# Which engine casts the K/V projection's input to bf16: VectorE or GpSimd

## The chip, the cores and the metric

The kernel runs on the eight NeuronCores of one Trainium2 chip. Each core works on two of the sixteen sequences and does not exchange anything with the others. The metric is the device time of the slowest core in microseconds (us). Engines are named as in the profile: PE is TensorE, DVE is VectorE, ACT is ScalarE, POOL is GpSimd, SP is SyncE, whose queue issues most of the DMAs.

## The reference, cut to what matters

One transformer layer: causal attention whose weights are a squared softplus instead of a softmax, layer norm, a feed-forward network with fake-quantised weights and a low-rank addition, layer norm.

```python
# x: (16, 2048, 1024), 16 heads of 64
qkv = jnp.einsum('btc,fc->btf', x, w_qkv)          # q, k, v
scores = jnp.einsum('bhqd,bhkd->bhqk', q, k) * 64 ** (-0.5)
p = jax.nn.softplus(scores) ** 2 * causal
attn = p / (jnp.sum(p, axis=-1, keepdims=True) + 1e-09)
out = jnp.einsum('bhqk,bhkd->bhqd', attn, v)       # heads joined again
x = _layernorm(x + jnp.einsum('bto,co->btc', out, w_proj) + b_proj)
h = gelu(qat_lora_linear(x, W_fc, b_fc, A_fc, B_fc))
x = _layernorm(x + qat_lora_linear(h, W_proj, b_proj, A_proj, B_proj))
```

The change concerns the first of these lines only, and there the parts k and v.

## The kernel before, in words

The program is written instruction by instruction: every engine has its own list, and semaphores order the lists among each other. `kb.op` appends an operation with its waits, `kb.dma` a DMA. Nothing is reordered later, so an instruction that waits holds up all that stand behind it on its engine. DVE, ACT and POOL also wait for their own last operation before each new one.

A core works through these stages:

- The weights of the attention part are loaded and cast to bf16 (`staged_cast`, L200): a DMA brings 128x512 f32 values into one of the two halves of the staging buffer `g_wstg`, and DVE casts them to their place.
- Then, for each of the two sequences (`s`), **the K/V stage** (L394 to L449): for each of four groups of 512 tokens (`tg`) the transposed input is loaded into `a_xT` as bf16 (call at L397, function `load_xT` at L280), PE makes K of it in eight groups of eight matmuls (L404), whose results DVE evacuates (L413), and then V in eight groups of eight (L425, evacuated at L434, with a column of ones added at L443).
- **The attention stage** (L453 to L682): for each of four blocks of 512 queries (`j`). The first block's Q is made from an `a_xT` loaded by `load_xT` (L456, L463). The Q of blocks 1 to 3 is made between the heads of the block before ("weave", L507), from an `a_xT` that `load_xT_pool` loads (L299, called at L501). A block ends with its output projection and four layer norms (`ln_and_store`, L316). In each, POOL squares (L337) and issues the store of the result to `x1scr` (L381), which waits for DVE's normalising operation (L373).
- The feed-forward part, with the quantisation of its weights, for all 4096 tokens.

`load_xT` and `load_xT_pool` do the same in eight steps of 128x512 values, one for each 128 of the 1024 channels (`cc`), and differ in the engine that casts:

```python
vx = kb.dma("sync", ... out=g_wstg[half], in_=d_xT[...],
            waits=[stg_state["free"][slot], (sPE, st["xT_rd"])] + ...)
vc = kb.op("vector", ... E.tensor_copy(a_xT[...], g_wstg[half]),   # L291
           waits=[vx], inc=sDV)
stg_state["free"][slot] = (sDV, vc)
```

`free[slot]` is the cast that last emptied this half, and `xT_rd` the last matmul that reads `a_xT`. There is one `a_xT`, so a load begins when the last V matmul of the group before is done. The halves alternate, so two transfers can be under way, and the third waits for the first cast.

Of the kernel before, what the change touches and what calls it, by code (L numbers as in the profile page):

```python
# [107 lines left out]
def build_program():  # L108
# [27 lines left out]
    with es:  # L136
# [4 lines left out]
        sPE = Sem(es, nc, "sPE")  # L141
        sDV = Sem(es, nc, "sDV")
# [55 lines left out]
        stg_state = {"free": [NONE, NONE]}  # L198
# [17 lines left out]
        with esA:  # L216
# [44 lines left out]
            for cc in range(CC):  # L261
# [5 lines left out]
            st = {  # L267
                "xT_rd": 0,
                "psA_free": [0, 0, 0, 0],
                "psO_free": 0,  # L270
                "psU_free": 0,
                "psBC_free": 0,
                "xf_free": [0, 0],
                "ln_busy": 0,
                "ln_busy_ac": 0,
# [4 lines left out]
            def load_xT(t0, extra_waits=(), tag="R1"):  # L280
                region(tag)
                last = 0
                for cc in range(CC):
                    slot = stg_state.setdefault("slot", 0)
                    stg_state["slot"] = 1 - slot
                    vx = kb.dma("sync", lambda E, cc=cc, slot=slot, t0=t0: E.dma_start(
                        out=g_wstg[:, slot * 512:(slot + 1) * 512],
                        in_=d_xT[cc * 128:(cc + 1) * 128, t0:t0 + 512]),
                        waits=[stg_state["free"][slot],
                               (sPE, st["xT_rd"])] + (list(extra_waits) if cc == 0 else []))  # L290
                    vc = kb.op("vector", lambda E, cc=cc, slot=slot: E.tensor_copy(  # L291
                        a_xT[:, cc * 512:(cc + 1) * 512],
                        g_wstg[:, slot * 512:(slot + 1) * 512]),
                        waits=[vx], inc=sDV)
                    stg_state["free"][slot] = (sDV, vc)
                    last = dve_fence(a_xT[:, cc * 512 + 511: cc * 512 + 512])
                return last

            def load_xT_pool(t0):  # L299
                last = 0  # L300
                for cc in range(CC):
                    slot = stg_state.setdefault("slot", 0)
                    stg_state["slot"] = 1 - slot
                    vx = kb.dma("sync", lambda E, cc=cc, slot=slot, t0=t0: E.dma_start(
                        out=g_wstg[:, slot * 512:(slot + 1) * 512],
                        in_=d_xT[cc * 128:(cc + 1) * 128, t0:t0 + 512]),
                        waits=[stg_state["free"][slot], (sPE, st["xT_rd"])])
                    vc = kb.op("gpsimd", lambda E, cc=cc, slot=slot: E.tensor_copy(
                        a_xT[:, cc * 512:(cc + 1) * 512],
                        g_wstg[:, slot * 512:(slot + 1) * 512]),  # L310
                        waits=[vx], inc=sPL)
                    stg_state["free"][slot] = (sPL, vc)
                    last = vc
                return (sPL, last)
# [75 lines left out]
            for s in range(SEQ):  # L390
                base = s * T
                kv_war = [(sPE, sPE.n)] if s > 0 else []
                region("R1")
                for tg in range(4):  # L394
                    w = kv_war if tg == 0 else []
                    xw = ([(sDV, wqkv_dv)] + consts_waits) if (s == 0 and tg == 0) else []
                    xtg_ready = load_xT(base + tg * 512, extra_waits=w + xw)  # L397
                    for kf in range(CC):
                        bank = kf % 4
                        w = [(sDV, xtg_ready), (sDV, st["psA_free"][bank])]  # L400
                        if s == 0 and tg == 0 and kf == 0:
                            w.append((sDV, wqkv_dv))
                        for cc in range(CC):
                            kb.op("tensor", lambda E, bank=bank, cc=cc, kf=kf: E.matmul(  # L404
                                psA[:, bank * 512:(bank + 1) * 512],
                                a_wqkv[:, cc * 3 * C + C + kf * 128: cc * 3 * C + C + (kf + 1) * 128],
                                a_xT[:, cc * 512:(cc + 1) * 512],
                                start=(cc == 0), stop=(cc == CC - 1)),
                                waits=(w if cc == 0 else []),
                                inc=(sPE if cc == CC - 1 else None))  # L410
                            if cc == 0:
                                w = []
                        vk = kb.op("vector", lambda E, bank=bank, kf=kf, tg=tg: E.tensor_copy(  # L413
                            a_K[:, kf * T + tg * 512: kf * T + (tg + 1) * 512],
                            psA[:, bank * 512:(bank + 1) * 512]),
                            waits=[(sPE, sPE.n)], inc=sDV)
                        st["psA_free"][bank] = vk
                        dve_fence(a_K[:, kf * T + (tg + 1) * 512 - 1: kf * T + (tg + 1) * 512])
                    for tc in range(4):
                        tch = tg * 4 + tc  # L420
                        for fh in range(2):
                            bank = (tc * 2 + fh) % 4
# [686 lines left out]
```

How the kernel before makes its waits and increments, by code:

```python
        def run(E, fn=fn, w=w, inc=inc, inck=inck):  # L77
            for (h, v) in w:
                if callable(v):
                    v = v()
                if v > 0:
                    E.wait_ge(h, v)
            inst = fn(E)
            if inc is not None:
                inst.then_inc(inc.h, inck)
# [22 lines left out]
def build_program():  # L108
# [936 lines left out]
                        stB["ln_busy_ac"] = st["ln_busy_ac"]  # L1045
                        stB["xo_free"] = st["xo_free"]
                        stB["sm_free"] = st["sm_free"]
                    stB["lnq"].append(epi)
            for epi_fn in stB["lnq"]:
                epi_fn()
            stB["lnq"] = []
            finals = [(s.h, s.n) for s in pOUT.sems]
            kb.raw("gpsimd", lambda E: [E.wait_ge(h, v) for (h, v) in finals if v > 0])
            kb.emit()
    return nc
```

## Time and profile before

| | |
|---|---|
| median of 2 runs | 5842.78 us (5841.59 to 5843.97) |
| profiled execution | 5849.38 us |
| its span, on core 3 (the slowest of 8, 5794.8 to 5847.8 us) | 5847.8 us |
| PE matmuls busy | 3359.3 us (57%) |
| DVE busy | 2012.8 us (34%) |
| ACT busy | 1832.2 us (31%) |
| POOL busy | 192.9 us (3%) |
| mean granted TensorE clock, core 3 | 0.671 |

The profile is that of one execution on its slowest core. Busy times of the engines overlap and their sum is not the span. A group's row gives the line, the engine, the operation, what it writes and reads, how often it ran, its busy time and the mean duration of one, and behind the second bar the idle time of the engine just ahead of it with what ended it. In the timeline a row is a start, a length and one or more merged instructions. The K/V stages lie from about 190 to 375 us and from 1814 to 1994 us, the attention stages between and after them, and the feed-forward part begins at about 3380 us.

### The profile page before, as it was taken

The page shows a single profiled execution, that of the slowest core. Times are in us where ns is not written, and L with a number is a line of the kernel's source. Part 1 is how long each engine was busy: PE and PEld are TensorE (multiplying, and loading weights), DVE is VectorE, ACT ScalarE, POOL GpSimd, SP SyncE. Part 2 cuts the span into 40 slices and gives each one's busy share as a digit, 9 for nine tenths or more (in the row PEclk, how much of TensorE's full clock was granted, in tenths as well). Part 3 has the DMA queues.
Part 4 walks back from the last instruction along what each step waited for, and adds up shares of the span by engine and source line. Part 5 has one row for each costly group of instructions (what it writes and reads, how often), then busy time and mean ns, then how long its engine had stood idle before and what let it go on. Part 6 is the DMA issues. An engine that isn't in the chain of part 4 may idle for free. (4 is left out here: it accounts for less than half of the span.)

```text
span 5847.8 us, 51500 instructions; the slowest of 8 cores (5794.8 to 5847.8 us)
## 1 busy us (share of the span) xinstructions
PE 3359.3 (57%) x12354; PEld 1147.3 (20%) x12354; DVE 2012.8 (34%) x3490; ACT 1832.2 (31%) x2257; POOL 192.9 (3%) x182
## 2 busy tenths in 40 slices
PE   0464555655665555556556620112489888897897
PEld 0121111111102211111110000000134344443443
DVE  2234333333333343333333345888810111101001
ACT  0005463655670053646556700000011111111111
POOL 0000101000000001010000000000000000000000
PEclk9975656555557766565555555555578898888877
DMA  3210101000001201010000035111100000000000
GB/s 78 83 55 14 48 9 48 6 7 33 5 6 52 66 13 49 9 47 7 7 32 6 6 119 159 56 55 55 54 29 15 21 24 15 29 15 29 15 15 15
DMA packets 91381, 205.94 MB, mean 35 GB/s; under 512 B 16823, under 2 KB 17080, under 8 KB 91100
## 3 DMA queue, kind: packets, MB, share of 16 engines
q1 hardware_dynamic: 81820, 169.09, 9.8%
q0 software_dynamic: 9280, 33.56, 1.4%
q8 instruction: 120, 1.97, 0.1%
q14 instruction: 161, 1.32, 0.1%
HBM read 168.79 MB, written 33.82 MB: 35 GB/s over the span
## 5 line engine op out<-in xcount | busy, mean ns | idle before, releaser
L550 DVE TENSOR_TENSOR a_p<-a_ph 128x1024 bf16<-128x1024 bf16 x640 | 445.1, 695 | 1316.1 <-ACT a_ph L547 1173.9
L978 PE MATMUL psA<-b_Wp,b_h 128*128 128x512 bf16 x2048 | 594.2, 417 | 412.4 <-DVE b_Wp L815 391.0
L542 ACT ACTIVATE a_tE<-psA 128x1024 f32<-128x1024 f32 x640 | 655.4, 1024 | 531.3 <-PE psA L532 500.6
L547 ACT ACTIVATE a_ph<-a_tE 128x1024 bf16<-128x1024 f32 x640 | 676.2, 1057 | 61.9 <-DVE a_p L550 2.8
L532 PE MATMUL psA<-a_Q,a_K 64*128 64x512 bf16 x1280 | 632.7, 595 | 2.2 <-DVE a_Q L473 2.2
L578 PE MATMUL psO<-a_p,a_V 128*65 128x512 bf16 x640 | 331.7, 621 | 523.3 <-DVE a_p L550 314.6
L578 PE MATMUL psU<-a_p,a_V 128*65 128x512 bf16 x640 | 313.0, 589 | 512.7 <-DVE a_p L550 273.6
L950 ACT ACTIVATE b_h<-psO,g_bfccol 128x256 bf16<-128x256 f32 x256 | 121.4, 474 | 1049.9 <-PE psO L942 1048.5
L1006 DVE TENSOR_SCALAR b_u<-psU 16x256 bf16<-16x256 f32 x16 | 6.6, 412 | 1134.0 <-PE psU L986 1134.0
L934 PE MATMUL psO<-b_X1T,b_Wfc 128*128 128x256 bf16 x2048 | 312.0, 303 | 89.2 <-DVE b_Wfc L815 76.6
L404 PE MATMUL psA<-a_xT,a_wqkv 128*128 128x512 bf16 x512 | 128.5, 418 | 331.0 <-DVE a_xT L291 331.0
L950 ACT ACTIVATE b_h<-psBC,g_bfccol 128x256 bf16<-128x256 f32 x256 | 121.4, 474 | 595.8 <-PE psBC L942 595.6
L934 PE MATMUL psBC<-b_X1T,b_Wfc 128*128 128x256 bf16 x2048 | 302.9, 297 | 0.0
L978 PEld LDWEIGHTS psA<-b_Wp,b_h 128*128 128x128 bf16 x2048 | 167.5, 102 | 637.8 <-issue 494.3
L561 DVE TENSOR_TENSOR a_p<-a_p,g_masks 128x512 bf16<-128x512 bf16 x512 | 219.9, 430 | 56.8 <-DVE a_p L550 3.6
L934 PEld LDWEIGHTS psO<-b_X1T,b_Wfc 128*128 128x128 bf16 x2048 | 196.9, 106 | 163.8 <-issue 103.6
L578 PEld LDWEIGHTS psO<-a_p,a_V 128*65 128x65 bf16 x640 | 60.4, 144 | 798.4 <-issue 798.4
L578 PEld LDWEIGHTS psU<-a_p,a_V 128*65 128x65 bf16 x640 | 64.3, 141 | 751.8 <-issue 747.0
L934 PEld LDWEIGHTS psBC<-b_X1T,b_Wfc 128*128 128x128 bf16 x2048 | 194.0, 105 | 66.8 <-issue 8.5
L365 ACT ACTIVATE g_sm<-g_sm 128x1 f32<-128x1 f32 x64 | 13.0, 203 | 534.9 <-DVE g_sm L361 534.7
L601 ACT ACTIVATE g_rec<-g_rec 1x512 f32<-1x512 f32 x128 | 80.4, 628 | 311.2 <-DVE g_rec L596 311.2
L532 PEld LDWEIGHTS psA<-a_Q,a_K 64*128 64x128 bf16 x1280 | 80.9, 105 | 494.7 <-issue 493.0
(97 smaller groups left out, 3023.6 us busy)
## 6 DMA issues: line engine op xcount, KB each, us to landing
g_wstg<-xT SPq DMA_DIRECT2D x128, 256.0 KB
a_xf<-x SPq DMA_DIRECT2D x32, 512.0 KB
g_bc<-recb SPq DMA_DIRECT2D x128, 128.0 KB
x1scr<-g_xo POOLq DMA_DIRECT2D x32, 512.0 KB, 4.5
b_ws<-wfcT SPq DMA_DIRECT2D x32, 512.0 KB
b_ws<-wpF SPq DMA_DIRECT2D x32, 512.0 KB
b_x1f<-x1scr SPq DMA_DIRECT2D x32, 512.0 KB
b_ws<-wfcT SPq DMA_DIRECT2D x64, 256.0 KB
```

The lines of the kernel that those rows point to most:

```text
L365: v7 = kb.op("scalar", lambda E: E.activation(g_sm[:, 5:6], g_sm[:, 4:5], AF.Ln), waits=[(sDV, v6f)], inc=sAC)
L404: kb.op("tensor", lambda E, bank=bank, cc=cc, kf=kf: E.matmul(psA[:, bank * 512:(bank + 1) * 512], a_wqkv[:, cc * 3 * C + C + kf * 128: cc ...
L532: kb.op("tensor", lambda E, r2=r2, kc=kc, pb=pb, kchunk=kchunk, pp=pp: E.matmul(psA[:, (2 * pp + r2) * 512:(2 * pp + r2 + 1) * 512], a_K[p ...
L542: ve = kb.op("scalar", lambda E, pp=pp: E.activation(a_tE[:, :], psA[:, pp * 1024:(pp + 1) * 1024], AF.Exp, scale=0.125), waits=[(sPE, sco ...
L547: vl = kb.op("scalar", lambda E: E.activation(a_ph[:, :], a_tE[:, :], AF.Ln, bias=1.0), waits=[(sDV, st.get("ph_sq", 0))], inc=sAC)
L550: vsq = kb.op("vector", lambda E, pp=pp: E.tensor_tensor(a_p2[:, pp * 1024:(pp + 1) * 1024], a_ph[:, :], a_ph[:, :], ALU.mult), waits=[(sA ...
L561: vsq = kb.op("vector", lambda E, pp=pp, r2=r2, r4=r4: E.tensor_tensor(a_p2[:, pp * 1024 + r2 * 512: pp * 1024 + (r2 + 1) * 512], a_p2[:, ...
L578: kb.op("tensor", lambda E, kc=kc, r2=r2, h=h, pp=pp, psAV=psAV: E.matmul(psAV[0:65, :], a_V[:, kc * (H * 65) + h * 65: kc * (H * 65) + (h ...
L601: vl1 = kb.op("scalar", lambda E: E.activation(g_rec[0:1, 512:1024], g_rec[0:1, 0:512], AF.Ln), waits=[(sDV, vr1)], inc=sAC)
L934: kb.op("tensor", lambda E, psF=psF, cc=cc, f=f: E.matmul(psF[:, 0:256], b_Wfc[:, cc * FF + f * 128: cc * FF + (f + 1) * 128], b_X1T[:, cc ...
L950: vg = kb.op("scalar", lambda E, psF=psF, pp=pp, f=f: E.activation(b_h[:, pp * 256:(pp + 1) * 256], psF[:, 0:256], AF.Gelu, bias=g_bfccol[ ...
L978: kb.op("tensor", lambda E, q=q, tc2=tc2, oh=oh, pp=pp, f=f: E.matmul(psA[:, q * 512:(q + 1) * 512], b_h[:, pp * 256 + tc2 * 128: pp * 256 ...
```

## The change

The K/V stage's call of `load_xT` becomes a call of `load_xT_pool`, which gets an argument for waits of its first DMA. So the eight casts of each of the 2 x 4 K/V loads are made by POOL and signalled on its semaphore `sPL`, for which the K matmuls now wait. The loads of the first query block keep `load_xT`. Lines behind the new one have a number higher by one in the changed kernel.

```diff
-            def load_xT_pool(t0):
+            def load_xT_pool(t0, extra_waits=()):
...
-                        waits=[stg_state["free"][slot], (sPE, st["xT_rd"])])
+                        waits=[stg_state["free"][slot], (sPE, st["xT_rd"])] +
+                              (list(extra_waits) if cc == 0 else []))
...
-                    xtg_ready = load_xT(base + tg * 512, extra_waits=w + xw)
+                    xtg_t = load_xT_pool(base + tg * 512, extra_waits=w + xw)
                     for kf in range(CC):
                         bank = kf % 4
-                        w = [(sDV, xtg_ready), (sDV, st["psA_free"][bank])]
+                        w = [xtg_t, (sDV, st["psA_free"][bank])]
```

On DVE, at the start of the first K/V stage of the kernel before, the casts of a load stand between those of the weights and the evacuations of K:

```order
L208 CAST a_wproj<-g_wstg 128x512 x16
L291 CAST a_xT<-g_wstg 128x512 x8
L413 CAST a_K<-psA 128x512 x8
L434 CAST a_V<-psA 128x8x64 x2
L443 COPY a_V<-g_ones 128x16
```

In the changed kernel the same place on DVE reads:

```order
L208 CAST a_wproj<-g_wstg 128x512 x16
L414 CAST a_K<-psA 128x512 x8
L435 CAST a_V<-psA 128x8x64 x2
L444 COPY a_V<-g_ones 128x16
L435 CAST a_V<-psA 128x8x64 x2
```

The eight casts are gone from between weights and evacuations, and likewise ahead of each of the seven other groups of tokens.

On POOL, where the second sequence begins in the kernel before, the last layer norms of the first sequence are followed by the eight casts of the first weave load of the second:

```order
L337 TENSOR_TENSOR g_xo<-g_pre 128x1024
L381 DMA x1scr<-g_xo 128x1024
L337 TENSOR_TENSOR g_xo<-g_pre 128x1024
L381 DMA x1scr<-g_xo 128x1024
L308 CAST a_xT<-g_wstg 128x512 x8
L337 TENSOR_TENSOR g_xo<-g_pre 128x1024
```

In the changed kernel the same place on POOL reads:

```order
L338 TENSOR_TENSOR g_xo<-g_pre 128x1024
L382 DMA x1scr<-g_xo 128x1024
L338 TENSOR_TENSOR g_xo<-g_pre 128x1024
L382 DMA x1scr<-g_xo 128x1024
L309 CAST a_xT<-g_wstg 128x512 x40
L338 TENSOR_TENSOR g_xo<-g_pre 128x1024
```

The 32 casts of the K/V stage have come ahead of the eight of the weave load, behind the issue of the last x1 store.

On PE, the first K matmuls of the kernel before with the semaphores that they wait for:

```order
L404 MATMUL psA<-a_xT,a_wqkv 128x512 [waits sDV]
L404 MATMUL psA<-a_xT,a_wqkv 128x512 x7
L404 MATMUL psA<-a_xT,a_wqkv 128x512 [waits sDV]
L404 MATMUL psA<-a_xT,a_wqkv 128x512 x7
L404 MATMUL psA<-a_xT,a_wqkv 128x512 [waits sDV]
```

In the changed kernel, the fourth and fifth group of eight (of the first four, only the first waits for `sDV` too):

```order
L405 MATMUL psA<-a_xT,a_wqkv 128x512 [waits sPL]
L405 MATMUL psA<-a_xT,a_wqkv 128x512 x7
L405 MATMUL psA<-a_xT,a_wqkv 128x512 [waits sPL,sDV]
L405 MATMUL psA<-a_xT,a_wqkv 128x512 x7
L405 MATMUL psA<-a_xT,a_wqkv 128x512 [waits sPL,sDV]
```

The order of the matmuls is the same; the wait for the load has gone from DVE's semaphore to POOL's.

## Rows read from the trace of the kernel before

**Rows 1.** Cores: median span and mean granted TensorE clock of each die.

```profile
die 0 (median of its cores): 5837.3 us, clock 0.672
die 1 (median of its cores): 5804.8 us, clock 0.678
```

**Rows 2.** Page, costliest groups: busy us, mean ns | idle us before, releaser.

```profile
L404 PE MATMUL psA<-a_xT,a_wqkv 128*128 128x512 bf16 x512 | 128.5, 418 | 331.0 <-DVE a_xT L291 331.0
```

**Rows 3.** Who waited for whom, 190 to 400 us: total us, times, longest.

```profile
PE psA L404 <- DVE a_xT L291: 255.1, 4, 205.7
```

**Rows 4.** Tile a_xT: count, duration ns min/median/max, first and last start us.

```profile
L291 DVE CAST a_xT<-g_wstg x80: 426/427/428, 193.3 to 2010.2; 128x512 bf16<-128x512 f32 x80
L308 POOL CAST a_xT<-g_wstg x48: 604/614/1160, 410.1 to 2580.4; 128x512 bf16<-128x512 f32 x48
```

**Rows 5.** Timeline, a load in K/V stage: start us, length us, operation [idle before <-releaser].

```profile
238.75 0.43 DVE L291 CAST a_xT<-g_wstg 128x512 bf16<-128x512 f32 x1 [1.44 <-DMA g_wstg<-xT]
239.45 0.43 DVE L291 CAST a_xT<-g_wstg 128x512 bf16<-128x512 f32 x1 [0.28 <-DMA g_wstg<-xT]
242.47 0.43 DVE L291 CAST a_xT<-g_wstg 128x512 bf16<-128x512 f32 x1 [2.59 <-DMA g_wstg<-xT]
...
250.32 0.43 DVE L291 CAST a_xT<-g_wstg 128x512 bf16<-128x512 f32 x1 [0.40 <-DMA g_wstg<-xT]
...
251.00 15.79 PE L404 MATMUL psA<-a_xT,a_wqkv 128*128 128x512 bf16 x64 [15.22 <-DVE a_xT L291]
...
254.74 0.69 DVE L413 CAST a_K<-psA 128x512 bf16<-128x512 f32 x1 [4.00 <-PE psA L404]
...
258.33 0.69 DVE L413 CAST a_K<-psA 128x512 bf16<-128x512 f32 x1 [1.03 <-PE psA L404]
```

**Rows 6.** SP's queue, that load: all eight transfers, and the third alone.

```profile
235.91 11.73 SPq L286 DMA_DIRECT2D g_wstg<-xT  x8
...
239.36 0.33 SPq L286 DMA_DIRECT2D g_wstg<-xT  x1
```

**Rows 7.** Windows, that load: PE, PEld, DVE, ACT, POOL busy, PEclk, DMA share, GB/s.

```profile
235.00:252.00 17.00, 1.78 (x7) 0.60 (x6) 4.31 (x10) 0.00 (x0) 0.00 (x0) 0.68 0.40 124
```

**Rows 8.** Timeline, start of the second sequence.

```profile
1813.75 0.81 DVE L373 TENSOR_SCALAR g_xo<-g_pre,g_sm 128x1024 f32<-128x1024 f32 x1 [1.30 <-ACT g_sm L368]
1814.67 0.96 DVE L291 CAST a_xT<-g_wstg 128x512 bf16<-128x512 f32 x2
1815.23 0.59 POOL L381 DMA_DIRECT2D x1scr<-g_xo  x1 [5.49 <-DVE a_xT L291]
...
1828.43 15.55 PE L404 MATMUL psA<-a_xT,a_wqkv 128*128 128x512 bf16 x64 [28.68 <-DVE a_xT L291]
```

**Rows 9.** GpSimd's loads in attention: SP's transfers, then GpSimd's casts, of two loads.

```profile
407.09 14.15 SPq L304 DMA_DIRECT2D g_wstg<-xT  x8
...
424.45 0.61 POOL L308 CAST a_xT<-g_wstg 128x512 bf16<-128x512 f32 x1 [2.15 <-DMA g_wstg<-xT]
...
2027.53 13.78 SPq L304 DMA_DIRECT2D g_wstg<-xT  x8
...
2031.26 1.07 SPq L304 DMA_DIRECT2D g_wstg<-xT  x2
...
2030.48 1.35 POOL L308 CAST a_xT<-g_wstg 128x512 bf16<-128x512 f32 x2 [214.66 <-DMA g_wstg<-xT]
...
2043.74 1.36 POOL L308 CAST a_xT<-g_wstg 128x512 bf16<-128x512 f32 x2 [2.94 <-DMA g_wstg<-xT]
```

**Rows 10.** Timeline, GpSimd's casts behind the issue of an x1 store.

```profile
633.32 0.59 POOL L381 DMA_DIRECT2D x1scr<-g_xo  x1 [5.13 <-DVE g_xo L373]
633.91 1.65 POOL L308 CAST a_xT<-g_wstg 128x512 bf16<-128x512 f32 x2
```

**Rows 11.** Timeline of PE, the next burst of K matmuls.

```profile
1873.49 16.90 PE L404 MATMUL psA<-a_xT,a_wqkv 128*128 128x512 bf16 x64 [15.70 <-DVE a_xT L291]
```

## The prediction

> **What bounds the kernel now.** I read the cores first. Core 3 is the slowest and belongs to the slower die, whose median is 32.5 us above the other's at a granted TensorE clock of 0.672 against 0.678 [rows 1]. The sum below is made against core 3's profiled execution, 5849.38 us, which holds a span of 5847.8 us and 1.6 us around it; the median of the runs shown is 5842.78 us, 6.6 us below it, and I carry the difference over to that median.
>
> Next I read the costliest groups for one that touches the change. The K/V projection's matmuls (L404) are busy for 128.5 us, and PE stood idle for 331.0 us before them, all of it put down to the DVE cast of L291 [rows 2]. That looks like a large prize, but the waits of that stage take most of it away: 205.7 us of it is one wait, from the program's start to the first matmul, in which the weights are loaded [rows 3]. Another 28.68 us is the wait at the start of the second sequence [rows 8]. The other six loads of xT leave 331.0 - 205.7 - 28.68 = 96.6 us, 16.1 us each. So PE really waits for each of these loads, and it will wait for whichever engine casts them.
>
> The tile's view says what one cast costs on each engine: 427 ns on DVE and 614 ns on GpSimd, for the same 128x512 form [rows 4]. GpSimd already makes 48 of them in the attention stage.
>
> The timeline then shows what a load is made of [rows 5]. The casts come in pairs, the first at 238.75 and 239.45, and the next pair begins at 242.47; the idle time between them is put down to the DMAs. The load has two staging halves, so each half goes round four times: transfer, cast, next transfer into the half just emptied. The SP queue issues the first transfer at 235.91 and its third at 239.36, 0.18 us behind the end of the first cast at 239.18 [rows 6]; its data is cast at 242.47, 3.1 us behind the issue. A round is thus 0.43 + 0.18 + 3.1 = 3.7 us, and four of them, with the lag of the second half, make the 14.84 us from 235.91 to 250.75. In that window the DMA engines are busy for 0.40 of the time [rows 7], so the load is bound by the latency of this circle and not by bandwidth. A longer cast lengthens the circle.
>
> **The change part by part.** *Removed from DVE:* 64 casts of 427 ns, 27.3 us of busy time. DVE is idle around them, and the next thing in its queue, the first evacuation of K, cannot run until PE has read the loaded tile. Worth nothing.
>
> *Added to GpSimd:* 64 casts of 614 ns. GpSimd has no other work in the K/V stage of the first sequence. Each is 0.187 us longer than the one removed. The path through one staging half holds four casts in a row, so a load grows by 4 x 0.187 = 0.75 us. Seven loads of this kind (four in the first sequence, three in the second) make 5.2 us. The second cast of a pair cannot start before the first is over: GpSimd's pair takes 1.36 us for two casts [rows 9], a spacing of about 0.75 us, and DVE's pair has a spacing of 0.70 [rows 5]. That adds 0.05 to 0.1 us once a load, some 0.5 us in all.
>
> *Semaphores from GpSimd instead of DVE.* The nearest row is the load of the attention stage: casts begin at 2030.48, so the first ends at 2031.09, and SP's second pair of transfers starts at 2031.26 [rows 9], 0.17 us later. DVE's own figure is 0.18 us [rows 6]. I take zero.
>
> *The landing seen by GpSimd.* From the first issue to the first cast it is 2.95 us there (2027.53 to 2030.48, rows 9) and 2.84 us on DVE. I take 0.1 us a load, 0.7 us.
>
> *What the whole load takes on GpSimd* bounds this from above. Two loads of before are cast by GpSimd with nothing of its own in their way: 407.09 to the last cast's end at 425.06, and 2027.53 to 2045.10, 17.97 and 17.57 us, mean 17.8 [rows 9]. A DVE load is 0.38 us shorter than PE's wait of 15.22 for it (251.00), so the six with a mean wait of 16.1 take 15.7 us. The difference, 2.1 us a load, is the upper end: 14.7 us for seven. The lower end is 0: rounds in which the other half's transfer is what delays. I stay near the cast's own 0.75 us, because those two loads share the DMA engines and SP's queue with attention's transfers.
>
> *The start of the second sequence.* Here the staged data is already there, and what the casts wait for is their place in their engine's queue. On DVE they stand behind the last layer norm's normalising operation, which ends at 1814.56, and the first two run from 1814.67 to 1815.63. On GpSimd they stand behind the issue of the x1 store, which itself waits for that operation and goes from 1815.23 to 1815.82 [rows 8]. A GpSimd pair behind such an issue starts at once (633.32 + 0.59 = 633.91) and took 1.65 us, but that was in attention, with DVE at work beside it; with DVE idle I take the 1.36 of the other pairs [rows 9, 10]. So the pair ends at 1817.18, 1.55 us later, and three more rounds add 0.56: 2.1 us. The bounds are 1.15 us (the issue alone, 1815.82 - 1814.67) and, with the pair of 1.65 us and rounds as long as the longer loads', 1.84 + 3/4 of 2.1 = 3.4 us. Nothing else waits in GpSimd's queue there: its next work is the weave load of the next query block.
>
> *The added wait of PE.* Each of the 64 K groups waits for GpSimd's semaphore as well as, in most, DVE's. Behind it stand the matmuls of the group. It is satisfied long before in all but the first of a load, and the groups of before, each of which has one wait, follow each other with evacuations 1.72 us apart, eight matmuls at 0.215 [rows 5]; a satisfied wait does not show. I take 0; the other bound is the 0.25 us from the end of a load's last cast (250.32 + 0.43 = 250.75) to PE's start at 251.00 [rows 5], which would give 56 x 0.25 = 14 us if PE paid it at each satisfied wait too, and it does not pay it now.
>
> The Trainium skill bears on two of these terms. Its page "GPSIMD Engine Reference", section "Engine selection", has one-input work on GpSimd at roughly line rate, against about twice as slow for two inputs. By that rule alone the cast term would be near nothing; the trace says 614 against 427 ns, and the measurement decides. Its page "SBUF — State Buffer", section "SBUF: two separate sides", says that VectorE in a two-port mode or with two SBUF inputs and GpSimd hold a shared port pair exclusively, and casts of up to 1160 ns in attention, where DVE works beside them, agree with such a lock [rows 4]. In the K/V stage DVE has then only PSUM evacuations and a 128x16 copy, ended before the first cast, so by that rule nothing is added there.
>
> **Sum:** 5.2 + 0.5 + 0.7 + 2.1 = 8.5 us; I round up to 10 for the lean of the upper end. 5849.4 + 10 = 5859.4 against the profiled execution, and 5842.8 + 10 = **5853 us** against the median. That is 0.17%. About 2% (117 us) is what a measurement of this kernel can tell from no change, and all the waits the change can touch (96.6 + 28.7 us) hardly exceed it.
>
> **The rivals.** *The longer load (5861 us).* If the 17.8 us of GpSimd's loads is GpSimd's own and not attention's traffic, seven loads at 2.1 and one at 3.4 us give 18.1 us: 5861. For it: both undisturbed GpSimd loads are longer than the mean DVE load. Against it: the semaphore and landing times above agree to 0.1 us between the engines. It would be right if a K/V load took over 17 us from issue to last cast.
>
> *Nothing (5843 us).* If the pairs are really paced by the two transfers sharing the 16 engines, a cast that ends later frees bandwidth for the other half, which lands sooner. For it: the lags inside a pair vary in before. Against it: the busy share of 0.40.
>
> *Not slower, by TensorE's clock (5837 us).* After each load PE's first eight matmuls run at the lower of its levels (the first K evacuation comes 3.7 us after the start, over 0.4 us a matmul) and later ones at 0.215 (0.69 + 1.03 = 1.72 us for eight) [rows 5]. When the step up comes varies: the 64 K matmuls take 15.55 us in one burst and 16.90 us in the next [rows 8, 11], 0.7 us to either side of the middle. If every load's shift brought the favourable case, eight bursts would gain 8 x 0.7 = 5.6 us. The granted clock of the die matters more: 0.006 of clock goes with 32.5 us [rows 1], so a rise of 0.0018 pays for the whole 10 us, and 0.003 gives 16 us, hence 5837. Longer idle stretches speak faintly for it; that two thirds of the time lies in stages which the change leaves alone speaks against.
>
> *The change does not do what it says.* GpSimd's order shows 40 casts in a row where 8 were, so this has no chance worth a number.
>
> **How the numbers follow.** Forecast 0.50, the longer load 0.22, nothing 0.12, the clock 0.14, and 0.02 for something unforeseen of larger size. The likeliest, 5853, is the prediction. The range goes from 5838 (most of the clock's case, nothing included) to 5873: the longer load's 5861, plus 5.6 us of unfavourable bursts, plus about 6 us, under half of the 14 us bound on PE's wait. None of the cases comes near 2% either way, so 0.96 is on within 2%, with 0.03 slower and 0.01 faster for the unforeseen.
>
> **What would show it.** Right: the K/V casts on GpSimd at about 614 ns, in pairs; PE's idle time before the K matmuls 336 to 345 us instead of 331.0, released by GpSimd; DVE's busy time down by 27 us and GpSimd's up by 39; six loads with a mean wait near 17 us; the first K matmul of the second sequence about 2.1 us later behind the last layer norm's normalising operation; the attention stages as long as before. Wrong: casts of another length with DVE idle, gaps between K groups on PE, waits of 18 us and more (the longer load), or attention and the feed-forward stage moving by more than the load stages do (the clock).

## The result and the profile after

| | kernel before | changed kernel |
|---|---|---|
| median, runs on the same chip | 5831.12 us (42 runs, 5811.45 to 5856.67) | 5845.81 us (43 runs, 5829.01 to 5883.29) |
| ratio of the times | | 1.003 (95%: 1.0019 to 1.0042) |
| profiled execution | 5849.38 us | 5836.41 us, span 5834.9 us on core 5 |
| DVE busy | 2012.8 us | 1985.5 us |
| POOL busy | 192.9 us | 232.0 us |

The change costs 0.30%, 17.5 us of 5831 (11 to 24.5); the medians differ by 14.7 us. That is within 2%, as forecast, and the median lies 7 us under the forecast of 5853. But the kernel before is itself faster in these runs than the 5842.78 from which the forecast started, so the size of the effect has to be read from the ratio: 17.5 us where 10 were forecast.

One execution is no measure of 10 us, as the cores of the profiled one show: this execution of the changed kernel has a shorter span than that of the kernel before, whose die 0 had a granted clock of 0.672 [rows 1].

```profile
core 4: 5814.2 us, clock 0.677
core 5: 5834.9 us, clock 0.676
...
die 0 (median of its cores): 5817.4 us, clock 0.675
die 1 (median of its cores): 5826.5 us, clock 0.676
```

In both kernels an execution now and then has a die at a lower granted clock, and one such die moves the time by more than the change does; so beside the ratio I use the **clean cores**: in each execution the mean span of the cores of every die whose four cores all had a granted clock of 0.673 or more, and of these the mean over all executions of a kernel (4 to 26 of them, standard errors of 0.5 to 3 us). The limit of 0.673 is my choice; with 0.672, 0.674 or 0.675 in its place the differences below move by under 2.5 us, but for one that moves by 3.4.

Page of the changed kernel, busy times, the costliest group that answers to [rows 2], and the wait that answers to [rows 3]:

```profile
PE 3333.2 (57%) x12354; PEld 1139.9 (20%) x12354; DVE 1985.5 (34%) x3426; ACT 1833.8 (31%) x2257; POOL 232.0 (4%) x246
...
L405 PE MATMUL psA<-a_xT,a_wqkv 128*128 128x512 bf16 x512 | 128.9, 419 | 340.0 <-POOL a_xT L309 340.0
```

```profile
PE psA L405 <- POOL a_xT L309: 260.5, 4, 208.2
```

DVE lost 27.3 us and POOL gained 39.1, as 64 casts of 427 and of 613 ns make. PE's idle time before the K matmuls rose from 331.0 to 340.0 us, and is put down to POOL. The casts keep their lengths in the K/V stage (tile `a_xT`; to compare with [rows 4]):

```profile
L309 POOL CAST a_xT<-g_wstg x112: 609/613/1147, 195.0 to 2592.8; 128x512 bf16<-128x512 f32 x112
L291 DVE CAST a_xT<-g_wstg x16: 426/427/428, 382.2 to 2023.4; 128x512 bf16<-128x512 f32 x16
```

The timeline of the load that answers to [rows 5, 6]:

```profile
238.43 12.62 SPq L304 DMA_DIRECT2D g_wstg<-xT  x8
...
241.53 1.36 POOL L309 CAST a_xT<-g_wstg 128x512 bf16<-128x512 f32 x2 [33.60 <-DMA g_wstg<-xT]
245.28 0.61 POOL L309 CAST a_xT<-g_wstg 128x512 bf16<-128x512 f32 x1 [2.40 <-DMA g_wstg<-xT]
246.11 0.61 POOL L309 CAST a_xT<-g_wstg 128x512 bf16<-128x512 f32 x1 [0.21 <-DMA g_wstg<-xT]
249.19 1.36 POOL L309 CAST a_xT<-g_wstg 128x512 bf16<-128x512 f32 x2 [2.47 <-DMA g_wstg<-xT]
252.92 0.61 POOL L309 CAST a_xT<-g_wstg 128x512 bf16<-128x512 f32 x1 [2.38 <-DMA g_wstg<-xT]
253.75 0.61 POOL L309 CAST a_xT<-g_wstg 128x512 bf16<-128x512 f32 x1 [0.21 <-DMA g_wstg<-xT]
...
254.61 7.73 PE L405 MATMUL psA<-a_xT,a_wqkv 128*128 128x512 bf16 x29 [16.32 <-POOL a_xT L309]
```

The circle is the same: pairs of casts, then a wait of some 2.4 us for the transfer that was issued when the half became free. From SP's first issue to the end of the last cast it is now 254.36 - 238.43 = 15.93 us, where it was 14.84. One load of one core scatters by more than the change, so the table takes PE's waits from all eight cores of each profile. The start of the second sequence, to compare with [rows 8]:

```profile
1817.68 0.81 DVE L374 TENSOR_SCALAR g_xo<-g_pre,g_sm 128x1024 f32<-128x1024 f32 x1 [0.94 <-ACT g_sm L369]
1819.15 0.59 POOL L382 DMA_DIRECT2D x1scr<-g_xo  x1 [5.13 <-DVE g_xo L374]
1819.75 1.37 POOL L309 CAST a_xT<-g_wstg 128x512 bf16<-128x512 f32 x2
1820.55 9.64 SPq L304 DMA_DIRECT2D g_wstg<-xT  x6
...
1833.89 2.72 PE L405 MATMUL psA<-a_xT,a_wqkv 128*128 128x512 bf16 x6 [28.73 <-POOL a_xT L309]
```

The two casts stand behind the issue of the x1 store and take 1.37 us. From the end of the normalising operation (1818.49) to PE's start it is 15.40 us; before it was 1828.43 - 1814.56 = 13.87.

All kernels that ran, in one table. The waits are means over the eight cores of one profile: PE's idle time before the K matmuls of the six ordinary loads, and the stretch from the last normalising operation to the first K matmul of the second sequence. They are left out for the last two kernels, whose first matmuls wait cast by cast. The last column is the mean span of the clean cores beside that of the kernel before, run between on the same chip. The three groups of runs were made on three chips, so the changed kernels are compared with the kernel before of their own row.

| kernel | a K/V load's wait | second sequence | ratio (95%) | clean cores, this / before |
|---|---|---|---|---|
| before | 16.09 | 14.13 | | |
| before again | 15.95 | 13.87 | 1.0013 (0.9978 to 1.0047) | 5796.7 / 5799.4 |
| changed | 16.98 | 15.61 | 1.003 (1.0019 to 1.0042) | |
| changed again | 16.91 | 15.96 | 1.0026 (0.9997 to 1.0056) | 5815.8 / 5799.4 |
| changed, third time | 16.98 | 15.86 | 1.0063 (1.0014 to 1.0112) | 5814.0 / 5800.9 |
| DVE, cast in two pieces | 17.35 | 15.31 | 1.001 (0.9981 to 1.0038) | 5810.0 / 5799.4 |
| GpSimd, cast made twice | 20.48 | 18.38 | 1.0114 (1.006 to 1.0167) | 5834.3 / 5799.4 |
| DVE casts, GpSimd work beside | 16.12 | 14.09 | 1.0009 (0.9978 to 1.0039) | 5803.8 / 5798.3 |
| delay of 10 us | 16.03 | 14.16 | 1.0027 (0.9996 to 1.0059) | 5808.3 / 5798.3 |
| delay of 25 us | 16.09 | 14.34 | 1.0052 (1.001 to 1.0093) | 5824.3 / 5798.3 |
| first two transfers early | 14.02 | 14.42 | 0.9996 (0.9962 to 1.0031) | 5797.5 / 5800.9 |
| eight staging places, DVE | | | 0.9807 (0.9759 to 0.9856) | 5672.7 / 5800.9 |
| eight staging places, GpSimd | | | 0.9846 (0.9803 to 0.9888) | 5691.7 / 5800.9 |

### The profile page after: what moved, and what is told of

It reads as the page before. It is cut to its first block and busy times, and to the rows that moved or that the text cites. A ratio compares the mean times of both kernels' runs of the same rounds, so it can differ in the third digit from the quotient of the medians.

```text
span 5834.9 us, 51500 instructions; the slowest of 8 cores (5812.4 to 5834.9 us)
## 1 busy us (share of the span) xinstructions
PE 3333.2 (57%) x12354; PEld 1139.9 (20%) x12354; DVE 1985.5 (34%) x3426; ACT 1833.8 (31%) x2257; POOL 232.0 (4%) x246
## 3 DMA queue, kind: packets, MB, share of 16 engines
q14 instruction: 162, 1.33, 0.1%
## 5 line engine op out<-in xcount | busy, mean ns | idle before, releaser
L979 PE MATMUL psA<-b_Wp,b_h 128*128 128x512 bf16 x2048 | 582.3, 411 | 413.1 <-DVE b_Wp L816 391.7
L405 PE MATMUL psA<-a_xT,a_wqkv 128*128 128x512 bf16 x512 | 128.9, 419 | 340.0 <-POOL a_xT L309 340.0
```

The costliest lines, as they stand in the source:

```text
L979: kb.op("tensor", lambda E, q=q, tc2=tc2, oh=oh, pp=pp, f=f: E.matmul(psA[:, q * 512:(q + 1) * 512], b_h[:, pp * 256 + tc2 * 128: pp * 256 ...
```

## The experiments

### The two kernels again

No edit; the kernel before, and the changed one twice.

> The kernel before, unchanged, run against itself: it shows how far two sets of runs of the same program differ, and gives a second profile of eight cores. Every theory expects a ratio within 0.2% of 1 and, as the mean of the eight cores, 16.1 us of PE idle time at each of the six ordinary K/V loads (before: 96.6 us for six).

> The changed kernel once more, on the same chip as the control. Theory A (each load is longer by four times the cast's extra 0.187 us and nothing else happens): about 0.9 us more idle time a load, 17.0 us instead of 16.1, some 7 us in all, ratio 1.001 to 1.002. Theory B (there is a second cost of about 10 us beside the loads, as 17.5 us were measured): the idle times as in A, but a ratio near 1.003 again, and the rest of the time in a stage that the loads do not touch.

> The changed kernel a third time. In the profiles so far its six ordinary K/V waits are 0.9 us longer each and the one at the second sequence 1.8 us from the last normalising operation, 8.3 us in all, while its timed runs lie 14.7 to 17.5 us above those of before (and dve_split's and pool_twice's cores that kept their clock lie above before's by about what their loads add). Theory A (8 to 9 us and the scatter of runs): a ratio of 1.001 to 1.002 here, and the stages before the first load and behind the attention as long as in before. Theory B (a second, real cost of 7 us): a ratio of 1.003 again and one stage outside the loads longer in this profile too, by some 4 us or more.

The waits repeat within 0.14 us a load and 0.35 us at the second sequence, and the clean cores of one kernel within 3 us. So the change is seen three times: 0.9 us more for each load, 1.8 us more at the second sequence, and 16.4 and 13.1 us on the clean cores (5815.8 - 5799.4, 5814.0 - 5800.9; standard errors 1.3 and 2.9).

### DVE with a longer cast

The kernel before, with each cast of a K/V load made as two of 128x256:

```diff
-                    vc = kb.op("vector", lambda E, cc=cc, slot=slot: E.tensor_copy(
...
+                    nsp = 2 if tag == "R1" else 1
+                    wd = 512 // nsp
+                    for hf in range(nsp):
+                        vc = kb.op("vector", lambda E, cc=cc, slot=slot, hf=hf, wd=wd: E.tensor_copy(
...
+                            waits=([vx] if hf == 0 else []), inc=sDV)
```

> The kernel before, with each K/V cast made by DVE in two pieces of 128x256, so that a cast takes about as long as GpSimd's or longer (estimate 0.65 to 0.75 us for both pieces) but nothing is on GpSimd. Theory A (the length of the cast is all): 0.9 to 1.3 us more idle time a load and 8 to 11 us in all, the same law as in the changed kernel. Theory C (it is GpSimd itself, its semaphore, its place in the queue, or DMAs that suffer from it): clearly less time than the changed kernel costs, at the same length of cast.

Timeline of a load, the last two pairs of rounds:

```profile
227.62 12.93 SPq L286 DMA_DIRECT2D g_wstg<-xT  x8
...
238.27 0.69 DVE L294 CAST a_xT<-g_wstg 128x256 bf16<-128x256 f32 x2 [2.38 <-DMA g_wstg<-xT]
239.36 0.69 DVE L294 CAST a_xT<-g_wstg 128x256 bf16<-128x256 f32 x2 [0.40 <-DMA g_wstg<-xT]
242.20 0.69 DVE L294 CAST a_xT<-g_wstg 128x256 bf16<-128x256 f32 x2 [2.15 <-DMA g_wstg<-xT]
243.55 0.69 DVE L294 CAST a_xT<-g_wstg 128x256 bf16<-128x256 f32 x2 [0.66 <-DMA g_wstg<-xT]
...
244.49 16.61 PE L407 MATMUL psA<-a_xT,a_wqkv 128*128 128x512 bf16 x64 [17.00 <-DVE a_xT L294]
```

A half is emptied after 0.69 us instead of 0.427, and a load's wait grows from 16.02 (the mean of the two profiles of the kernel before) to 17.35: 1.33 us for 0.263 of cast, 5.1 times. DVE does this with its own semaphore. So it is the length of the cast that costs, and the load shows no further cost of the engine that makes it. The whole sum is 7 x 1.33 for the loads and 15.31 - 14.00 = 1.3 for the second sequence, 10.6 us; the clean cores show 10.6 (standard error 1.3), while the ratio of 1.001 (0.9981 to 1.0038) is too coarse to tell. Here loads and total agree.

### GpSimd with a cast of twice the length

The changed kernel, each cast of a K/V load made twice:

```diff
-            def load_xT_pool(t0, extra_waits=()):
+            def load_xT_pool(t0, extra_waits=(), twice=0):
...
+                    for rp in range(1 + twice):
...
-                    xtg_t = load_xT_pool(base + tg * 512, extra_waits=w + xw)
+                    xtg_t = load_xT_pool(base + tg * 512, extra_waits=w + xw, twice=1)
```

> The changed kernel with each K/V cast made twice on GpSimd (the same values are written again), which lengthens a cast by about 0.75 us. Theory A: four rounds of 0.75 us, and 0.75 us once more for the second half's cast behind the first's: 3.0 to 3.8 us more idle time a load than the changed kernel, 24 to 30 us in all. Theory D (rounds are paced by the transfers, and a longer cast is partly hidden): clearly under 3 us a load. If the second cost of theory B grows with GpSimd's work, the total is well above 30 us while the idle times before the K matmuls are not.

```profile
232.88 15.96 SPq L304 DMA_DIRECT2D g_wstg<-xT  x8
...
245.37 1.36 POOL L310 CAST a_xT<-g_wstg 128x512 bf16<-128x512 f32 x2 [1.39 <-DMA g_wstg<-xT]
246.98 1.36 POOL L310 CAST a_xT<-g_wstg 128x512 bf16<-128x512 f32 x2 [0.25 <-DMA g_wstg<-xT]
249.95 1.36 POOL L310 CAST a_xT<-g_wstg 128x512 bf16<-128x512 f32 x2 [1.61 <-DMA g_wstg<-xT]
251.70 1.36 POOL L310 CAST a_xT<-g_wstg 128x512 bf16<-128x512 f32 x2 [0.39 <-DMA g_wstg<-xT]
...
253.31 8.86 PE L406 MATMUL psA<-a_xT,a_wqkv 128*128 128x512 bf16 x30 [20.56 <-POOL a_xT L310]
```

The cast grows by 0.75 us and the load by 20.48 - 16.96 = 3.52, 4.7 times. Three sizes of cast (0.187, 0.263 and 0.75 us longer) now give 5.0, 5.1 and 4.7 times their extra. That is what four rounds of a half would make, and once more the second cast of the last pair, which stands behind the first; hardly anything of an extra is hidden by the other half's transfer. With 7 x 4.46 for the loads (20.48 - 16.02) and 18.38 - 14.00 = 4.4 for the second sequence, the sum against the kernel before is 35.6 us; the clean cores show 34.9, from four executions.

### Does GpSimd's work beside DVE cost?

The kernel before, and in each of its K/V loads GpSimd makes a copy of 128x512 that nobody waits for:

```diff
+                    if tag == "R1":
+                        kb.op("gpsimd", lambda E: E.tensor_copy(
+                            g_xo[:, 0:512], g_masks[:, 0:512]),
+                            waits=[vx, st["xo_free"]] + consts_waits, inc=sPL)
```

> The kernel before (K/V casts on DVE), with 64 further GpSimd copies of 128x512 in the K/V stages, one beside each cast, for which nobody waits. Theory A (only the length of the circle of transfer and cast counts): K/V waits of 16.0 us as in before and no more time, ratio within 0.1% of 1. Theory C (GpSimd's work in this stage costs something itself, by its instructions, its port or its semaphores): 5 to 8 us more, in the loads or behind them.

```profile
230.39 0.43 DVE L291 CAST a_xT<-g_wstg 128x512 bf16<-128x512 f32 x1 [1.42 <-DMA g_wstg<-xT]
230.65 0.63 POOL L296 CAST g_xo<-g_masks 128x512 f32<-128x512 bf16 x1 [32.23 <-DMA g_wstg<-xT]
231.21 0.43 DVE L291 CAST a_xT<-g_wstg 128x512 bf16<-128x512 f32 x1 [0.40 <-DMA g_wstg<-xT]
```

In these rows both engines keep their lengths with an overlap of 0.17 us. Not every cast does. The tile's view of core 0 has 867 ns as the longest cast on DVE, where the kernel before has 428 [rows 4]:

```profile
L291 DVE CAST a_xT<-g_wstg x80: 426/427/867, 187.7 to 2019.0; 128x512 bf16<-128x512 f32 x80
```

On each core 60 of the 64 DVE casts overlap a GpSimd copy, and 8 to 12 of them take 0.45 to 0.87 us; the others take their 427 ns. That is too rare to show in the loads, which stay at 16.12.

The ratio's interval includes 1; the clean cores are 5.5 us longer (standard error 2.1; 3.4 with a limit of 0.675). In the profile some of this has a place that is not GpSimd's. Cores 0 and 1 need 138 to 139 us for the matmuls of the first K/V stage, the other six 119 to 120. Below is that stage, from the first K matmul to the start of the first query block's load, on core 0 and then core 2 (columns as in [rows 7]):

```profile
200.70:386.80 186.10, 137.76 (x512) 55.98 (x512) 57.03 (x102) 0.00 (x0) 15.71 (x25) 0.75 0.12 34
207.30:374.40 167.10, 118.22 (x502) 51.60 (x512) 57.14 (x102) 0.00 (x0) 15.70 (x25) 0.86 0.13 38
```

The same work has a granted clock of 0.75 on one core and of 0.86 on the other. The kernel before has this too, with no such copies: on its cores 0 and 1 the stage's matmuls take 141.5 and 139.6 us. So GpSimd's being busy is no cause that the waits show, and a small one that only the clean cores would show is neither shown nor excluded.

### Does the feed-forward part pay more than the shift?

A later start could cost more than itself, if the long stages behind it run worse for it. The kernel before, with DVE clearing a buffer between attention and the feed-forward part, which waits for the last of these operations (8, and in another kernel 20):

```diff
+            for _ in range(8):
+                dly = kb.op("vector", lambda E: E.memset(b_z[:, :], 0.0),
+                            waits=W["pe"] + W["ac"], inc=sDV)
+            W["dv"] = [(sDV, dly)]
```

> The kernel before, with eight dependent DVE memsets of 128x1024 f32 in a row between attention and the feed-forward part (estimate 5 to 9 us); nothing else is touched. It asks whether the time of later stages depends on when they begin: the 15 feed-forward tiles between the first and the last result of the rank-16 product take 1546 us in before on undisturbed cores, 1550 to 1552 in the changed kernel, 1557 in prefetch2's one undisturbed core. Theory E (TensorE's granted clock in the tiles depends on how the program's earlier stages lie): the tiles' time moves by several us against before, and the total does not move by the delay alone. Theory F (the tiles' time is scatter, or belongs to the kernels' other differences): the tiles take 1546 us and the total grows by the delay alone.

> As delay8 with twenty memsets (estimate 12 to 22 us). Theory E: a tiles' time that again differs from 1546 us, and not in proportion to the delay. Theory F: 1546 us, the total longer by the delay alone, 2.5 times that of delay8.

Tile `b_z` of the two: duration min/median/max, first and last start.

```profile
L705 DVE MEMSET b_z<- x8: 912/912/912, 3428.4 to 3437.2; 128x1024 f32 x8
```

```profile
L705 DVE MEMSET b_z<- x20: 912/912/912, 3425.9 to 3450.2; 128x1024 f32 x20
```

The delays are 3438.1 - 3428.4 = 9.7 and 3451.1 - 3425.9 = 25.2 us, each longer than estimated; the clean cores are longer by 10.0 and 26.0. A delay costs what it lasts, and the feed-forward tiles behind the shorter one take 1545.8 us, as the 1546 of the kernel before. This also shows that the clean cores resolve 10 us, and that the ratio alone (1.0027, interval from 0.9996) hardly does.

### The first two transfers early

The kernel before, with the wait for the last V matmul moved from the transfers to the cast, so that the two staging halves are filled while PE still reads the old `a_xT`:

```diff
-                        waits=[stg_state["free"][slot],
-                               (sPE, st["xT_rd"])] + (list(extra_waits) if cc == 0 else []))
+                        waits=[stg_state["free"][slot]] + (list(extra_waits) if cc == 0 else []))
...
-                        waits=[vx], inc=sDV)
+                        waits=[vx, (sPE, st["xT_rd"])], inc=sDV)
```

> The kernel before (DVE casts), where the wait for the last V matmul is moved from the transfers of load_xT to its casts, so that the first two transfers of a load run under the V matmuls. Theory A (a load is four rounds of transfer and cast in a row): the first transfer, 2.8 us, falls out of each of the six ordinary K/V loads and the two Q loads; 13.2 us of idle time a load instead of 16.0, 20 to 23 us less in all, ratio near 0.996. Theory D (the transfers' common bandwidth paces the load): less than that, about 1 us a load.

```profile
224.73 0.96 DVE L290 CAST a_xT<-g_wstg 128x512 bf16<-128x512 f32 x2
...
228.37 0.43 DVE L290 CAST a_xT<-g_wstg 128x512 bf16<-128x512 f32 x1 [2.69 <-DMA g_wstg<-xT]
228.99 0.43 DVE L290 CAST a_xT<-g_wstg 128x512 bf16<-128x512 f32 x1 [0.19 <-DVE a_xT L290]
...
237.16 3.15 PE L403 MATMUL psA<-a_xT,a_wqkv 128*128 128x512 bf16 x7 [14.06 <-DVE a_xT L290]
```

The first pair of casts needs no transfer any more (no idle time in its row), and three rounds of 3.7 us are left. PE's wait falls from 16.02 to 14.02 us, 2.0 us where 2.8 were expected, and that for the two loads of the first query block falls to 15.14 from 17.18 and 16.91. So eight loads should give 16 us. The clean cores show 3.4 and the ratio 0.9996, and the 20 to 23 us that were expected are missed. This is the converse of the changed kernel: a gain in the loads that the total does not have. I find differences in two places. One is the matmuls of both K/V stages, which take 134 to 139 us on four of the eight cores and 118 to 121 us on the others. The other is the fifteen feed-forward tiles (from the first to the last of the sixteen operations that write `b_u`, L1006 in the kernel before). Their windows on two cores (columns as in [rows 7]), first core 4 of the kernel before, then core 1 of this one:

```profile
4224.00:5768.00 1544.00, 1303.01 (x7080) 649.48 (x7199) 211.63 (x360) 277.81 (x570) 74.31 (x60) 0.88 0.06 21
```

```profile
4222.00:5824.00 1602.00, 1382.37 (x7200) 663.46 (x7200) 211.51 (x360) 278.30 (x570) 74.30 (x60) 0.83 0.06 20
```

The same fifteen tiles take 1544 us at a granted clock of 0.88 and 1602 at 0.83. Core 1 is one of the cores that the clean measure leaves out; on core 6, the only one of this profile with a granted clock of 0.673, they take 1556.6. Whether the early transfers have anything to do with either place, one profile can't say.

### Eight staging places

The kernel before, with the eight transfers of a K/V load or of the first query block's in eight places (the two halves of `g_wstg` and buffers that attention uses only later), none waiting for a cast of its own load, and the first group of matmuls waiting cast by cast:

```diff
+            stage = [(g_wstg, 0), (g_wstg, 512), (a_tE, 0), (a_tE, 512),
+                     (a_xf, 0), (a_xf, 512), (a_xf, 1024), (a_xf, 1536)]
...
+                    vs.append(kb.dma("sync", ... waits=[free[cc]] + ...
...
+                        waits=[vs[cc]] + ([(sPE, st["xT_rd"])] if cc == 0 else []), inc=SEM)
...
-                                waits=(w if cc == 0 else []),
+                                waits=(w if cc == 0 else []) + ([xtg[cc]] if kf == 0 else []),
```

> Casts on DVE, but all eight transfers of the K/V and Q loads go to eight staging places (the two halves of g_wstg, a_tE and a_xf, idle in this stage) and run under the V matmuls; only the first cast waits for the last V matmul, and the first group of matmuls waits cast by cast. Theory A: what is left of a load is eight casts in a row, 8 x 0.64 = 5.1 us, less the seven matmuls that run among them: some 4 us instead of 16, so about 12 us less at each of eight loads, 9 us at the second sequence and up to 13 at the first load: 100 to 120 us less, and up to 2 us more a load if TensorE then starts its bursts at the higher level: ratio 0.977 to 0.983.

> As stage8_dve with the casts of these loads on GpSimd. Casts stand in a row at 0.75 us instead of 0.64, eight in each of ten loads: theory A expects 0.9 to 1.0 us a load and 9 to 10 us in all above stage8_dve. A theory by which GpSimd costs the changed kernel a further 7 us wherever it casts expects 15 us or more.

Page and waits of the one with DVE, then its timeline at a K/V load:

```profile
L433 PE MATMUL psA<-a_xT,a_wqkv 128*128 128x512 bf16 x512 | 131.5, 404 | 231.6 <-DVE a_xT L319 231.1
```

```profile
231.99 0.95 DVE L319 CAST a_xT<-g_wstg 128x512 bf16<-128x512 f32 x2
...
232.56 0.38 PE L433 MATMUL psA<-a_xT,a_wqkv 128*128 128x512 bf16 x1 [2.20 <-DVE a_xT L319]
233.04 0.96 DVE L319 CAST a_xT<-a_tE 128x512 bf16<-128x512 f32 x2
...
234.15 15.26 PE L433 MATMUL psA<-a_xT,a_wqkv 128*128 128x512 bf16 x61 [0.15 <-DVE a_xT L319]
```

With nothing to wait for but the casts, PE is back 2.20 us after the last V matmul. Its idle time before the K matmuls falls by 331.0 - 231.6 = 99.4 us (the very first load among it, behind the weights), and before the Q matmuls from 32.6 to 6.0 on the cores of the two pages; the sum is 126.0, and the clean cores show 128.2, where 100 to 120 were expected. This version beats both kernels: 0.9807 (0.9759 to 0.9856) from six executions, a median of 5722.79 us.

The same with GpSimd's casts reaches 0.9846 and 5691.7 on the clean cores, 19.0 us behind DVE's. That is twice the 9 to 10 us expected for the casts, and the expectation took 15 us or more as the sign of a further cost of GpSimd. The profiles place most of it in the loads. A load's wait and its 64 K matmuls together take 20.63 us instead of 19.04, mean of six loads on eight cores; at the second sequence it is 37.81 instead of 33.76, and 20.55 instead of 19.25 for the first query block. The six, the one and the two make 9.5 + 4.1 + 2.6 = 16.2 us. So each load costs 1.6 us more where 0.9 to 1.0 was expected; why, these runs do not show.

## Why the prediction was right, and where not

**What bounds the load: right.** The circle of transfer, cast and next transfer is what PE waits for. Taking the circle away (eight places) takes the wait away, and lengthening the cast lengthens it. The prediction's count of it was loose: four rounds of 3.7 us already fill its 14.84 us, with nothing left for the lag of the second half. Over the 48 ordinary loads (six on each core) of the kernel before's first profile, from SP's first issue, it is 3.0 us to the first cast, three rounds of 3.62, 1.4 of lag in the last pair and the last cast of 0.43, 15.7 us in all.

**The cast, the second cast and the landing** were 0.75, 0.05 to 0.1 and 0.1 us a load, some 0.92 together; measured 16.96 - 16.02 = 0.94. Seven loads make 6.6 us, where 6.4 were forecast. Within them two terms were mis-sized, and that the sum came out is in part luck: five times 0.187 is 0.93 by itself, and the longer DVE cast, which has no other landing, follows the same factor. The landing's 0.1 is nothing: on the load shown the first cast comes 3.10 us behind the issue, against 2.84, but over 48 loads it is 3.02, 3.06 and 3.03 us in the three profiles of the changed kernel against 3.00 and 3.02. The second cast is worth more than 0.07: the lag within the last pair is 1.47 to 1.61 us, against 1.24 and 1.41 in the kernel before, about a fifth share of the cast's extra.

**The start of the second sequence:** forecast 2.1, measured 15.81 - 14.00 = 1.8 us (means of three and of two profiles). Its steps are in the rows: behind the x1 store's issue, at once, 1.37 us for the pair.

**PE's added wait: right at nothing.** The K matmuls are busy for 128.9 us against 128.5, with 419 ns against 418 [rows 2], and the wait of 0.25 us at a load's end is as before. The 14 us of the other bound are not there.

**The Trainium skill.** The page "GPSIMD Engine Reference", section "Engine selection", would have the cast term near nothing; the traces do not agree, with 613 against 427 ns in all profiles, and five times that difference in each load is all that the loads lose. The lock of the page "SBUF — State Buffer", section "SBUF: two separate sides", was rightly given no term here: the 512 K/V casts of each profile of the changed kernel take 609 to 623 ns. With GpSimd at work beside DVE's casts, the trace agrees with such a lock in part only: 8 to 12 casts a core are longer, up to 867 ns, and some 50 others that overlap a GpSimd copy are not.

**The sum: too small.** By the rows the terms make 6.6 + 1.8 = 8.4 us (forecast 8.5). The two loads of the first query block, which DVE still casts, come to 17.55, 17.73 and 18.04 us in the three profiles of the changed kernel, against 16.91 to 17.49 in the five profiles whose K/V loads are as before; that is about 1 us more for both, with no cause that I found. That makes 9.4. Timed were 16.4 and 13.1 us on the clean cores, and 17.5 (11 to 24.5) by the ratio. So 4 to 8 us of the effect stand in no load. The step that failed is the last one of the sum, "I round up to 10 for the lean of the upper end": it took the loads' delay for the whole effect, with 1.5 us for all else, and the runs show 4 to 8 us more than the loads. The median came out near 5853 all the same, because the kernel before was 11.7 us faster in these runs than where the forecast started (5831.12 against 5842.78) and the two errors are opposed; that is luck.

**What is still open** is these 4 to 8 us. Excluded are the later start as such (a delay costs what it lasts) and a longer cast as such (with DVE's own, and with GpSimd's at twice the length, loads and total agree to 1 us). A profile can be split into stages, and I compare the two profiles of the changed kernel in which all cores are clean with three profiles whose K/V loads are as before (the kernel before on its clean die, GpSimd work beside, delay of 10 us). Attention, from the first Q matmul to the last normalising operation, is as before: 1417.9 and 1416.7 us against 1417.9, 1415.5 and 1414.5 in the first sequence, 1417.0 and 1415.8 against 1416.9, 1416.1 and 1416.9 in the second. Two places are longer. The first K matmul starts at 206.6 and 204.1 us against 202.7, 201.0 and 199.5, of which the first load's own term is 0.9. But in the third profile of the changed kernel it starts at 197.9, and over all cores the two profiles of the kernel before differ by 4.5 us there (204.6 and 200.1). The fifteen feed-forward tiles take 1551.7 and 1550.3 us against 1546.2, 1546.8 and 1545.8, some 5 us, which would be most of the rest. They go with the granted clock of that stretch, as the windows of the kernel before, core 4, above and of the changed one, core 5, show:

```profile
4254.00:5808.00 1554.00, 1337.18 (x7200) 650.69 (x7200) 211.33 (x360) 278.77 (x570) 74.31 (x60) 0.87 0.06 20
```

But the third profile of the changed kernel has tiles of 1543.9 to 1548.5 us on its cores 2 to 5. GpSimd's cast made twice has them at 1549.2 with no excess in its total, and the kernel with two early transfers, whose loads are shorter, has them longer. So I can say where part of it lies in two profiles, and not that the change sets it.

**The rivals.** *The longer load* forecast 18.1 us, the number nearest to the timed one, and its mechanism is refuted: a load takes 15.93 us from issue to last cast in the rows above, not over 17, and PE's wait grew by 0.94 and not by 2.1. A total alone would have proved it right. *Nothing* is refuted by the loads and by an interval that begins at 1.0019. *Not slower, by the clock* had the wrong sign: the matmuls of the two K/V stages, without the waits, take 240.2 us in both clean profiles of the changed kernel against 239.3 and 238.6 in the kernel before, on its clean die, and in the one with a delay of 10 us, so its bursts of matmuls gained nothing. That the clock matters more than the change is right, and it is why a single profile of the changed kernel was shorter than that of the kernel before.

## What to carry to other kernels

Where a buffer has two halves and PE waits for the last of eight steps, each nanosecond of the step that empties a half was paid about five times a load here: count the rounds, and multiply the difference of one cast by them before moving it to an engine that has time. The larger lever is the circle itself: with a place for every transfer the same loads gave back 1.9%, seven to ten times what the choice of engine costs.

For effects of 0.2% on eight cores, compare PE's waits over all cores of a profile, and time against the same kernel on the same chip; one span of one core says nothing at this size.

## What was not expected of the hardware

- The extra of a cast is hardly hidden by the other half's transfer, although the DMA engines are busy for 0.40 of the time in the kernel before [rows 7]: the factor stays at 4.7 to 5.1 from 0.187 to 0.75 us.
- The same feed-forward tiles took from 1544 to 1602 us with the granted clock of their stretch between 0.88 and 0.83, and cores of the same execution differ so: 58 us, more than three times the change's effect.
- Two cores at a time (0 and 1, or 6 and 7, say) can have a lower granted clock in a single K/V stage: the same matmuls took 138 us at 0.75 for the stage against 118 at 0.86 on another core of the same die. In the five profiles whose K/V loads are as before (eight cores, two sequences) it shows in 14 of 80 stages, in the kernel before as well, and a core can still count as clean with it.
- Two transfers taken from the circle gave 16 us in PE's waits and 3.4 us in the time, while eight gave 126.0 us and 128.2. Why the small gain is lost and the large one is not remains open.
